# Routing stage: exponentials in PSUM, an earlier copy of the logits, one of four token tiles normalised by VectorE

## What was changed

The tile `expd` leaves SBUF and becomes partitions 32 to 63 of the PSUM bank whose partitions 0 to 31 hold the logits. ScalarE copies the logits of batch b+1 before it writes the high half of the weights, and no longer after it. For batches 2 to 7 ScalarE normalises three token tiles and VectorE the fourth, after `choose(b)` and before `split_low(b+1)`.

```diff
-        ("expd", [E, T], F32),
...
+    expd = bL[E:2 * E, :]
...
         def norm(b):
...
-            for n in range(NT):
+            for n in range(NT if b < 2 else NT - 1):
                 eng.activation(xn[u][:, n, :], x[u][:, n, :], ACT.Identity, scale=rstd[:, u, n:n + 1],
                                bias=shift[:, u, n:n + 1]).then_inc(xn_done.sem, 1)
...
-            eng.activation(expd[:, :], logits[:, b % 2, :], ACT.Exp, bias=nmax[:, 0:1],
+            eng.activation(expd, logits[:, b % 2, :], ACT.Exp, bias=nmax[:, 0:1],
                            accum_out=den[:, 0:1]).then_inc(exp_done.sem, 1)
...
             if b + 2 < B:
                 norm(b + 2)
+            if b + 1 < B:
+                copy_logits(b + 1)
             if b < 6:
                 split_weights((1, 0, 2)[b // 2], b % 2)
...
-            if b + 1 < B:
-                copy_logits(b + 1)
             early(b, 1)
             copy_pick(b)
...
+        def norm_last(b):
+            u, n = b % SLOTS, NT - 1
+            eng.wait_ge(shift_done.sem, shift_done.at(b))
+            eng.wait_ge(pe_merged.sem, pe_merged.at(b - SLOTS))
+            eng.tensor_scalar(xn[u][:, n, :], x[u][:, n, :], rstd[:, u, n:n + 1], shift[:, u, n:n + 1], ALU.mult,
+                              ALU.add).then_inc(xn_done.sem, 1)
...
-            eng.scalar_tensor_tensor(left[:, :], left[:, :], LOWEST / 2, expd[:, :],
+            eng.scalar_tensor_tensor(left[:, :], left[:, :], LOWEST / 2, expd,
                                      ALU.is_le, ALU.mult).then_inc(kept_done.sem, 1)
...
             choose(b)
+            if b + 2 < B:
+                norm_last(b + 2)
             if b + 1 < B:
                 split_low(b + 1)
             weigh(b)
```

More of the change, by code:

```diff
@@ L232, in route_tokens @@
     x, xn = [tiles[f"x_in{u}"] for u in range(SLOTS)], [tiles[f"xn_{u}"] for u in range(SLOTS)]
-    logits, top8, left, nmax, expd, den, rden, pick, pickT = (tiles[k] for k in (
-        "logits", "top8", "left", "nmax", "expd", "den", "rden", "pick", "pickT"))
+    logits, top8, left, nmax, den, rden, pick, pickT = (tiles[k] for k in (
+        "logits", "top8", "left", "nmax", "den", "rden", "pick", "pickT"))
     raw_w, u_in, u_blk, u_sq, u_half, tmp, ss, slope, om, e0, l0, gk, qk_w, qaug32 = (tiles[k] for k in (
```

## What the kernel has to compute

```python
xn = _layernorm(x, axis=-1)                              # x: (8, 512, 256)
logits = jnp.einsum('bsd,ed->bse', xn, gate_w) + gate_b  # 32 experts
probs = jax.nn.softmax(logits, axis=-2)                  # over the 512 tokens
vals_t, idx_t = jax.lax.top_k(probs.transpose(0, 2, 1), 8)
...
merged = jnp.einsum('bked,bke->bed', tok, vals)          # weighted sum of the picked tokens
...                                                      # expert MLPs, scatter back
x = x + attention(xn) + experts(xn)
...                                                      # second layer
```

## The kernel as it stood

| | us |
|---|---|
| median of 3 runs | 1341.86 (1333.27 to 1348.56) |
| the profiled execution's own time | 1341.21 |
| its span | 1339.5 |
| PE busy in the span | 1300.0 (97%) |
| DVE busy | 1045.3 (78%) |
| ACT busy | 951.3 (71%) |
| POOL busy | 317.8 (24%) |
| PE, DVE, ACT busy from 45 to 60 us (routing, 15 us) | 13.44, 11.17, 12.37 |
| granted TensorE clock from 30 to 45, 45 to 60, 60 to 75 us | 0.68, 0.77, 0.66 of full speed |

### Profiler output for the unedited kernel

How to read it: one execution, slowest core, us unless ns; L and a number is a source line. 1 busy time by engine, 2 the same in 40 slices (tenths; PEclk the granted TensorE clock), 3 DMA queues, 4 the chain that set the end, 5 groups by cost and what they waited for, 6 DMA issues and landing times. The chain is left out here.

```text
span 1339.5 us, 32254 instructions
## 1 busy us (share of the span) xinstructions
PE 1300.0 (97%) x11499; PEld 1092.7 (82%) x11499; DVE 1045.3 (78%) x3337; ACT 951.3 (71%) x2376; POOL 317.8 (24%) x693
## 2 busy tenths in 40 slices
PE   5999999999999999999999999999999799999999
PEld 3777879788887888787888878888887588888888
DVE  6658886889688778868886888698688867676673
ACT  5659885989598778959895988689598724444333
POOL 4514331232223313222321333132223200000000
PEclk8799999999999999999999999999999999999999
DMA  6543222232323323322332333233222321111100
GB/s 210 180 139 107 91 104 89 89 127 87 99 78 107 105 72 106 105 89 89 105 109 80 98 103 109 68 110 104 87 90 81 105 85 55 56 56 55 56 17 32
DMA packets 90831, 125.18 MB, mean 93 GB/s; under 512 B 8760, under 2 KB 77104, under 8 KB 90672
## 3 DMA queue, kind: packets, MB, share of 16 engines
q1 hardware_dynamic: 90352, 123.11, 28.3%
q10 hardware_dynamic: 320, 0.00, 0.0%
HBM read 103.69 MB, written 19.40 MB: 92 GB/s over the span
## 5 line engine op out<-in xcount | busy, mean ns | idle before, releaser
L1197 ACT ACTIVATE prob<-prob,low 128x512 f32<-128x512 f32 (+3 forms) x512 | 281.5, 553 | 104.0 <-DVE low L1358 103.7
L1358 DVE CUSTOM_DVE_ANT_0 prob<-at,mask 128x512 f32<-128x512 f32 (+3 forms) x512 | 220.0, 487 | 10.0 <-PE at L944 10.0
L931 PE MATMUL at<-w_hi,c_lo 128*128 128x386 f32 x512 | 188.0, 367 | 1.4 <-DVE area_raw L1303 1.4
L931 PE MATMUL at<-w_hi,c_hi 128*128 128x386 f32 x512 | 174.0, 340 | 0.0
L931 PE MATMUL at<-w_lo,c_hi 128*128 128x386 f32 x512 | 174.0, 340 | 0.0
L1371 DVE TENSOR_SCALAR prob<-prob,rec 128x512 f32<-128x512 f32 (+3 forms) x512 | 170.0, 396 | 4.5
L983 PE MATMUL at<-ident,prob 128*128 128x128 f32 x1280 | 164.3, 275 | 3.2 <-DVE low L1358 1.9
L1011 PE MATMUL at<-probT,v 128*32 128x512 f32 (+3 forms) x2048 | 151.1, 435 | 4.5 <-DVE probT L1381 2.6
L983 PEld LDWEIGHTS at<-ident,prob 128*128 128x128 f32 x1280 | 142.2, 140 | 10.8 <-DVE yT_lo L1387 1.6
L1507 POOL TENSOR_TENSOR area_sq<-area_sq 128x512 f32<-128x512 f32 x64 | 82.3, 1286 | 245.4 <-ACT area_sq L1161 245.4
L1011 PEld LDWEIGHTS at<-probT,v 128*32 128x32 f32 x2048 | 63.2, 109 | 92.1 <-issue 82.0
(11 more groups left out here) (257 smaller groups left out, 3263.3 us busy)
## 6 DMA issues: line engine op xcount, KB each, us to landing
area_w<-in_L_ffn_w SPq DMA_DIRECT2D x65, 1024.0 KB, 5.4
bias<-in_L_ffn_w SPq DMA_DIRECT2D x160, 32.0 KB, 4.4
x_in<-in_L_attn_x SPq DMA_DIRECT2D x8, 512.0 KB, 5.5
xr<-in_L_attn_x SPq DMA_DIRECT2D x8, 512.0 KB, 4.8
eo_d<-hidT SPq DMA_DIRECT2D x32, 128.0 KB, 1.8
x_d<-xr SPq DMA_DIRECT2D x8, 512.0 KB, 2.9
area_raw<-x_d SPq DMA_DIRECT2D x8, 512.0 KB, 3.8
out<-area_raw SPq DMA_DIRECT2D x7, 512.0 KB, 3.0
```

Source lines behind the costliest of these rows:

```text
L931: m = eng.matmul(bQ[n % 2][:, 0:W], a[:, (j // HP) % 2, k, n * P:(n + 1) * P], w[:, k, j % HP, :], start=start, stop=(k == KC - 1 and a is ...
L1197: eng.activation(sl, sl, ACT.Exp, scale=-1.0, bias=low[:, i:i + 1], accum_out=den[:, i:i + 1]).then_inc(exp_done.sem, 1)
L1358: eng.tensor_tensor_reduce(out=prob[s % 2][h][:, off[c]:off[c + 1]], in0=bC[i][:, at:at + (c + 1) * P], in1=mask[:, (NT - 1 - c) * P:T], s ...
```

## On the chip

The kernel now needs 0.58% more time.

The changed kernel took 1348.21 us (median of 20 executions, 1340.28 to 1349.6), the kernel before 1340.83 us in the same comparison (20 executions as well, one of them with 6780.77 us). The ratio is 1.0058 with a 95% interval of 1.0041 to 1.0074: slower by 0.58%, about 7.8 us.

A forecast was written before the change was run, and what follows sets the result against it. The prediction took ScalarE to set the pace of a routing turn, with VectorE's round then nearly filling it. It counted 0.3 to 0.5 us gained in each of six turns, 2 to 3 us from 1339.5: 1339 us, range 1331 to 1347.

The forecast's parts named there:

- Where it acts: The change acts only in the routing, roughly the first 80 of 1339.5 us; behind it TensorE is 97% busy, untouched.
- ScalarE sets the pace, so its 0.52 us per turn and the early logits gain 2 to 3 us: Routing turn: one tile fewer on ScalarE saves 0.52 us; early logits start VectorE's maximum up to 1.05 us earlier.
- The masking multiply, 0.2 us per turn: VectorE in the routing: exponentials in PSUM bring the multiply from a mean of 890 to about 674 ns.
- The tile on VectorE, an estimated 0.3 us: Routing, VectorE: the added tile operation costs an estimated 0.3 us, plus a new wait; low half, gate logits, weights queue behind.
- The wait for the merge: Routing, VectorE: the fourth tile's slot must be left by the previous turn's merge; still 0.3 to 0.5 us gained per turn.
- The rival that it named, with 1348 us: Routing: merge wait delays the low half about a microsecond every turn; some 6 us lost; no chance of its own given.
- the rival's reason: Routing: low half delayed by the merge wait, gate following it, and TensorE's idle time costing clock as well; some 6 us.
- the rival's idle time: TensorE's idle time in the routing, which the rival said costs it clock as well; no separate size given.

## Review

### Why the prediction was wrong

The prediction was 1339 us, 2 to 3 us less than before, with a range up to 1347; measured were 1348.21, 0.58% more than before.

**The main cause.** VectorE's new tile stands in its list in front of the low half of the turned tokens, on which the gate logits wait, and there, in four of its six turns, it was kept until GpSimd's subtraction of the attention weights was over. With the tile moved 3 us later in the list, behind the low half and the weighing, the kernel took 1338.98 us, ratio 1.0016 (0.9986 to 1.0046) instead of 1.0058 (1.0041 to 1.0074); at one granted clock, by a line fitted through the executions of all kernels, that is 4.1 us less than with the change, with a standard error of 0.4.

**Where it acts: right.** The change acts only in the routing, and what it did stayed there: in the two traces 7.2 us of the span's 8.0 us arose between the first and the last of VectorE's maxima, though about half of that goes with the lower clock (below).

**ScalarE sets the pace, so its 0.52 us per turn and the early logits gain 2 to 3 us: this gain did not come.** The work was removed (ScalarE's three tiles took 1.57 us, the four 2.06), but it was worth nothing. With all three parts and the tile later in VectorE's list, the time at one granted clock was that of the kernel before (1338.7 us both, standard errors 0.3 and 0.1). With the logits early, exponentials in PSUM and all four tiles back on ScalarE, the kernel took 1338.82 us against 1336.11, ratio 1.0019 (0.9982 to 1.0056). With the tile on VectorE where the change put it, ScalarE's idle time before the logits rose from 5.9 to 17.1 us. Why the saving gained nothing was not tested; TensorE had little idle time to give, busy for 35.3 of the 40 us from 20 to 60 us of the kernel before and for all of the 15 from 60 to 75.

**The masking multiply, 0.2 us per turn: right in size, wrong in kind.** Its mean fell from 890 to 679 ns. But six of the eight had taken about 0.66 us before; two had taken 1.57 and 1.59 us, beside GpSimd's subtraction. The first of them, in the kernel before:

```profile
27.82 2.19 POOL L517 TENSOR_TENSOR w_lo<-raw_w,w_hi 128x1024 fp32r<-128x1024 f32 x1
...
28.97 1.57 DVE L587 SCALAR_TENSOR_TENSOR left<-left,expd 32x512 f32<-32x512 f32 x1
```

The mean showed a hold by GpSimd in two turns, not a saving to be had in each. Read so, it pointed to what follows.

**The tile on VectorE, an estimated 0.3 us: this step failed.** No row stood behind the 0.3. It took 0.41 us where nothing held it and 1.10 us in the mean, and the prediction had no term for GpSimd. GpSimd computes the shift that the tile needs and starts its own 2.18 us subtraction right behind it. In the second turn the tile so started together with the subtraction and ended with it, 2.24 us later; in three more turns it started later, behind a merge, and still ended only 0.14 or 0.15 us after the subtraction. The low half, the gate logits and the next logits stood in line behind it. At one granted clock the change costs 4.1 us. Holding GpSimd's subtraction back takes away 2.2 of them, a fourth slot for the tile (no wait for the merge) then 0.8 more, and 1.1 were not traced further (the picks are still held, and the tile still stands in front). With the fourth slot made first, the slot takes away nothing and holding GpSimd back 3.3. With only that subtraction held back until the first half of the low half was done, so that the tile took 0.41 us (and the picks, held in its stead, 1.09 us), the kernel took 1340.23 us, ratio 1.0023 (1.0006 to 1.0041) instead of 1.0058 (1.0041 to 1.0074). With the tile alone moved to VectorE and the other two parts undone it took 1345.88 us, ratio 1.0062 (1.0034 to 1.0091).

The Trainium skill, in "SBUF — State Buffer", section "SBUF: two separate sides", says that VectorE and GpSimd share a pair of ports under an exclusive lock: an instruction of GpSimd, or one of VectorE in a two-port mode or (against a GpSimd instruction that reads SBUF) with two SBUF inputs, has it for its whole length if it starts first, and the other waits. By that rule the masking multiply with both inputs in SBUF can be held, and so can the tile and the picks if they run in a two-port mode, which no trace names; the multiply with its exponentials in PSUM can't. The traces agree: beside GpSimd's subtraction the multiply took 1.59 us, the tile 2.24 and the picks 1.09, and the multiply with its exponentials in PSUM 0.68 us.

**The wait for the merge: seen, but its part was misjudged both ways.** The forecast held it to be bearable. The rival that it named, with 1348 us, had the right queue behind the tile, and the right time in part by luck, as the wait was not the cause that the rival made it. It was 7.5 us of VectorE's time in the trace, yet with a fourth slot for the tile, so that no merge held it up, the kernel still took 1345.03 us, ratio 1.0062 (1.0032 to 1.0092), since in each turn from the second to the sixth the tile then took 2.23 to 2.25 us beside GpSimd's subtraction. The wait had covered the hold. Once the hold was away, the fourth slot was worth 0.8 us at one clock (standard error 0.4).

**The clock: only part of the rival's reason.** At one granted clock (0.990) the change costs 4.1 us by a line fitted through 134 executions. Its executions had a lower mean clock than the kernel before, 0.9856 against 0.9910, and by the same line that is 0.0054 x 930 = 5.0 us more, together 9.1 of the 9.2 us between the two means of those executions. The loss of clock lies in the first 130 us: from there to 1300 us the granted clock is 1.00 in every trace. Why it fell is left open, and with it about half of the measured loss. With GpSimd's subtraction held back the mean clock was 0.9903, nearly that of the kernel before, and the plain mean 6.7 us lower than with the change. TensorE was busy for 31.8 of the 40 us from 20 to 60 us after and for 35.3 before, at a granted clock of 0.70 against 0.74, which would fit the rival's idle time; but with GpSimd held back it was busy for only 30.7 of them, at 0.83, the version without the tile had a low mean, 0.9875, and no run changed TensorE's idle time by itself.

### What to carry to other kernels

Work moved off the busiest engine goes to a place in another engine's list, and what stands behind that place inherits all that can keep it: here the same tile cost 4 us at one clock in front of the low half and nothing behind the weighing. Before moving a step with SBUF operands to VectorE, look for what GpSimd does at that moment, above all right after it has produced the step's own input; a group whose mean lies well above its median (here 890 against 660 ns) can be the sign of such a hold. When a wait is taken away and the time stays, look at what the wait had covered.

### What the runs showed of the hardware

A 128x256 tensor_scalar of VectorE from SBUF to SBUF took 0.41 us alone and 2.24 us when it started 0.09 us behind a 2.18 us tensor_tensor of GpSimd, while GpSimd's instruction kept its length (2.17 to 2.20 us in every turn shown). Wherever the tile began while that instruction was running, in the changed kernel and with four slots, it ended 0.14 to 0.16 us after it. VectorE's operations with one operand in PSUM kept their length beside it: 1.29 us for the two subtractions of the low half, 0.68 us for the masking multiply.

The mean granted clock of one kernel's executions ranged from 0.982 to 0.996 with nothing changed, and the time with it, 1346.6 to 1332.5 us for the kernel before. In the routing TensorE changes between its two levels (2.4 and 1.2 GHz) several times, at other moments in each trace: in the changed kernel's the same 16 matmuls of a merge took 1.87 us in one turn and 3.46 us in another. A single trace of such a stage shows how a turn works, but its turn times can't be compared with another's to less than a microsecond or two; the trace of the four-slot version, for one, had a span of 1338.4 us, while the median of its executions was 1345.03.
